# One looked-up table becomes a gathered table, and the first one-hots are made from PSUM

**Profiler page.** One profiled execution on the slowest core, in us unless ns is written; L12 is line 12 of the kernel. 1 busy time (PEld: TensorE's weight loads), 2 busy tenths in 40 slices (PEclk: granted clock), 3 DMA queues, 4 the chain that ended last, 5 costly groups with the idle time before them and its releaser, 6 DMA issues.

```text
span 102.3 us, 3552 instructions
## 1 busy us (share of the span) xinstructions
PE 94.2 (92%) x1524; PEld 80.4 (79%) x1524; DVE 59.6 (58%) x127; ACT 51.5 (50%) x100; POOL 65.9 (64%) x72
## 2 busy tenths in 40 slices
PE   3999799979999999999999999999899999999971
PEld 3878476748878889899889898798889878878950
DVE  4499897699999997799306003821402740207532
ACT  4688979669999909926002524061340526025200
POOL 4678777877877777877777777777777777000000
PEclk9999999999999999999999999999999999999999
DMA  1899999999548999921222222222122122100000
GB/s 24 240 226 340 341 335 345 347 348 333 180 157 314 359 317 246 288 61 42 48 58 72 48 61 59 53 51 58 51 58 58 51 51 56 27 6 0 6 0 1
DMA packets 8582, 14.62 MB, mean 143 GB/s; under 512 B 1861, under 2 KB 5173, under 8 KB 8567
## 3 DMA queue, kind: packets, MB, share of 16 engines
q1 hardware_dynamic: 6577, 10.32, 32.0%
q0 software_dynamic: 1984, 4.07, 15.1%
q10 hardware_dynamic: 6, 0.01, 0.0%
HBM read 14.39 MB, written 0.00 MB: 141 GB/s over the span
## 4 chain that ended last, share of the span: by engine, by line
PE 63%; ACT 9%; DMA 8%; POOL 7%; issue 6%; DVE 5%; SPq 0%; POOLq 0%; ACTq 0%; DVEq 0%
PE ps L849 12%; PE ps L873 9%; PE ps L943 7%; POOL rows L292 7%; PE ps L818 7%; DMA raw<-in_tbl 6%; PE ps L840 6%; PE ps L822 6%; PE ps L798 4%; PE ps L801 4%; PE ps L866 3%; ACT hi L380 3%; PE ps L926 3%; ACT onehot L405 2%; DMA ids_sb<-in_ids_gather 2%
## 5 line engine op out<-in xcount | busy, mean ns | idle before, releaser
L292 POOL DMA_INDIRECT rows<-in_gather_tables,index x62 | 64.9, 1046 | 19.9 <-issue 17.7
L798 PE MATMUL ps<-onehot,hi 128*128 128x512 f32 (+4 forms) x60 | 23.4, 398 | 1.8 <-DVE onehot L562 1.2
L801 PE MATMUL ps<-onehot,lo 128*128 128x512 f32 (+4 forms) x60 | 22.8, 386 | 0.2 <-DVE lo L545 0.2
L431 ACT ACTIVATE feat<-ps 128x384 f32<-128x384 f32 (+2 forms) x17 | 8.4, 492 | 22.3 <-PE ps L840 22.3
L562 DVE TENSOR_SCALAR onehot<-ids_rep,row_no 128x1024 fp32r<-128x1024 int32 (+2 forms) x28 | 17.1, 658 | 2.5 <-ACT ids_rep L370 1.3
L818 PE MATMUL ps<-onehot,hi 128*128 128x256 f32 (+1 forms) x64 | 16.6, 297 | 0.2 <-DVE onehot L578 0.2
L798 PEld LDWEIGHTS ps<-onehot,hi 128*128 128x128 f32 (+2 forms) x60 | 11.7, 195 | 5.7 <-DVE onehot L562 2.7
L822 PE MATMUL ps<-onehot,lo 128*128 128x256 f32 (+1 forms) x64 | 15.7, 282 | 0.0
L545 DVE TENSOR_TENSOR lo<-raw,hi 128x1024 fp32r<-128x1024 f32 (+2 forms) x17 | 14.6, 870 | 1.3 <-ACT hi L380 0.7
L849 PE MATMUL ps<-feat 128*26 128x26 f32 x1024 | 13.2, 191 | 0.9 <-ACT feat L431 0.4
L849 PEld LDWEIGHTS ps<-feat 128*26 128x26 f32 x1024 | 10.9, 103 | 3.9 <-issue 1.9
(11 more groups left out here) (60 smaller groups left out, 92.2 us busy)
## 6 DMA issues: line engine op xcount, KB each, us to landing
raw<-in_tbl SPq DMA_DIRECT2D x8, 448.0 KB
ids_rep<-in_ids_oh SPq DMA_DIRECT2D x4, 512.0 KB, 6.6
rows<-in_gather_tables,index POOLq DMA_INDIRECT x62
w_pairs_sb<-in_w_pairs SPq DMA_DIRECT2D x1, 702.0 KB
raw<-in_tbl SPq DMA_DIRECT2D x3, 192.0 KB
raw<-in_tbl SPq DMA_DIRECT2D x4, 128.0 KB, 2.7
raw<-in_tbl SPq DMA_DIRECT2D x2, 256.0 KB, 4.8
w_dense_sb<-in_w_dense SPq DMA_DIRECT2D x1, 512.0 KB
```

Source lines behind the costliest of these rows:

```text
L292: pool.indirect_dma_start(out=rows[:, u % ROW_BUFS, m, :], out_offset=None, in_=gather_tables, in_offset=bass.IndirectOffsetOnAxis(ap=inde ...
L798: nc.tensor.matmul(out, hi[0:k, RING_AT[i] + c], matrix, start=(c == 0), stop=False)
L801: last = nc.tensor.matmul(out, lo[0:k, RING_AT[i] + c], matrix, start=False, stop=(c == CHUNKS[i] - 1))
```

**Starting point.**

| what | before |
|---|---|
| median of 3 runs | 103.9 us (103.62 to 104.65) |
| the profiled execution: its own time, its span | 104.12 us, 102.3 us |
| granted TensorE clock | 1.00 |
| busy: PE, PE weight load, DVE, ACT, POOL | 94.2, 80.4, 59.6, 51.5, 65.9 us |
| gathers on POOL | 62, mean 1046 ns |
| chain that ended last, by engine | PE 63%, ACT 9%, DMA 8%, POOL 7%, issue 6%, DVE 5% |
| HBM read | 14.39 MB |

**Computes.**

```python
e = jnp.stack([tbl_0[ids[:, 0]], ..., tbl_25[ids[:, 25]]], axis=1)   # 512 x 26 x 128
combined = jnp.concatenate([dense[:, None, :], e], axis=1)           # 512 x 27 x 128
gram = jnp.einsum('bfd,bgd->bfg', combined, combined)
z = jnp.concatenate([dense, gram[:, iu, ju]], axis=1)                # the 351 pairs f < g
h = jnp.concatenate([z, dense], axis=1)
h = jnp.maximum(h @ W_top1 + b_top1, 0.0)                            # 607 -> 512
h = jnp.maximum(h @ W_top2 + b_top2, 0.0)                            # 512 -> 256
y = h @ W_top3                                                       # 256 -> 1
```

**Patch.** Table 0 leaves the lookups and is gathered for all ids: ten tables are looked up and sixteen gathered, 64 gathers in place of 62, four in every tile's first unit. Group 1 is table 5 alone. TensorE spreads the first table's ids a second time, into bank 4, and DVE makes the first two one-hots from there; ACT's copy serves the later ones. The orders on the queues are written anew: loads, ACT, DVE's waits for gathers (26 in place of 27), and on TensorE the units 5 and 6 and, near the end, layer 2 of tile 2 and the units 18 and 19.

```diff
-ONEHOT = [2, 0, 5, 3, 4, 9, 10, 17, 18, 20, 22]
-SHARED = 1
+ONEHOT = [2, 5, 3, 4, 9, 10, 17, 18, 20, 22]
-GROUPS = [(0,), (1, 2), (3, 4), (5, 6)]
-PAIRS_OF_LAST = [(7, 8), (9, 10)]
+GROUPS = [(0,), (1,), (2, 3), (4, 5)]
+PAIRS_OF_LAST = [(6, 7), (8, 9)]
...
-GATHERED.insert(3, ONEHOT[SHARED])
...
-UNIT_DMAS = [NWIDE, NWIDE, NWIDE - 1, NWIDE - 1]
...
-    UNITS.append((tile, None, 0, UNIT_DMAS[tile]))
+    UNITS.append((tile, None, 0, NWIDE))
...
-        ps_ids = [ps[:, 6], ps[:, 7], ps[:, 3]]
+        ps_ids = [ps[:, 6], ps[:, 7]]
+
+        ps_first_ids = ps[:, 4]
...
             for k in range(3):
                 load_table(1, k)
-                load_table(2, k)
...
             high_part(0, 2)
             copy_ids(1)
-            copy_ids(2)
             high_part(1, 0)
-            high_part(2, 0)
...
+            def first_one_hots(n):
+
+                dve.wait_ge(first_ids_spread, 1)
+                for c in range(n):
+                    nc.vector.tensor_scalar(onehot_of(0, c), ps_first_ids, row_no[:, 0, c:c + 1], None,
+                                            ALU.is_equal).then_inc(onehot_ready, 1)
+                dve.wait_ge(ids_rep_ready, 1)
...
-            one_hots(0, 0, 2)
+            first_one_hots(2)
...
             let_gathers_in(4)
             low_part(1, 0)
             one_hots(1, 0, 1)
-            low_part(2, 0)
...
-            let_gathers_in(27)
+            let_gathers_in(26)
             last_one_hots(1, 0, 8)
...
-                        b = slice(HALF_B if i == SHARED else 0, B)
-                        matrix, out = onehot[0:k, (GROUP_START[g] + c) % OH_BUFS, j, b], ps_lookup[g][:, j, b]
+                        matrix, out = onehot[0:k, (GROUP_START[g] + c) % OH_BUFS, j], ps_lookup[g][:, j]
...
+            spread_first_ids()
             for i in range(SPREAD):
                 spread_ids(i)
             warm_up(2)
             lookup(0, 0, 8)
-            lookup(1, 0, 5)
+            lookup(1, 0, 10)
             unit_transpose(0)
-            lookup(1, 5, 10)
+            lookup(2, 0, 4)
             unit_transpose(1)
-            lookup(2, 0, 8)
+            lookup(2, 4, 8)
             unit_transpose(2)
...
             unit_transpose(17)
+            layer1_second_half(2)
             gram_products(3, 0)
+            layer2(2, 0, 2)
             unit_transpose(18)
+            layer2(2, 2, 4)
             gram_products(3, 1)
-            layer1_second_half(2)
+            unit_transpose(19)
             gram_products(3, 2)
-            unit_transpose(19)
-            layer2(2, 0, 2)
             unit_transpose(20)
             last_layer1_dense(2)
             gram_products(3, 3)
-            layer2(2, 2, 4)
```

More of the change, by code:

```diff
@@ L15 @@
 E = Q // R
-ONEHOT = [2, 0, 5, 3, 4, 9, 10, 17, 18, 20, 22]
-SHARED = 1
+ONEHOT = [2, 5, 3, 4, 9, 10, 17, 18, 20, 22]
 NOH = len(ONEHOT)
-ROWS = [1000] + [1250] * 2 + [1000] * 8
-GROUPS = [(0,), (1, 2), (3, 4), (5, 6)]
-PAIRS_OF_LAST = [(7, 8), (9, 10)]
+ROWS = [1000, 1250] + [1000] * 8
+GROUPS = [(0,), (1,), (2, 3), (4, 5)]
+PAIRS_OF_LAST = [(6, 7), (8, 9)]
 LAST = PAIRS_OF_LAST[0] + PAIRS_OF_LAST[1]
 HALF_B = B // 2
-CHUNKS = [8] + [10] * 2 + [8] * 8
+CHUNKS = [8, 10] + [8] * 8
 LAST_K = [rows - P * (chunks - 1) for rows, chunks in zip(ROWS, CHUNKS)]
@@ L35 @@
 HALF_START = [GROUP_START[-1], GROUP_START[-1] + LAST_CHUNKS]
-PIECES = [[(0, 2), (2, 4), (4, 8)]] + [[(0, 2), (2, 6), (6, 10)]] * 2 + [[(0, 8)]] * 8
+PIECES = [[(0, 2), (2, 4), (4, 8)]] + [[(0, 2), (2, 6), (6, 10)]] + [[(0, 8)]] * 8
 PIECE_ORDER = [(i, k) for g in GROUPS + PAIRS_OF_LAST for k in range(len(PIECES[g[0]])) for i in g]
 OH_BUFS, ID_BUFS = 8, 3
-SPREAD = 3
+SPREAD = 2
 OUT_GROUPS = len(GROUPS)
@@ L61 @@
 LOOKUPS = ONEHOT
-LAST_SLOT = LAST[0] - 1
-IN_SLOTS = ONEHOT[:SHARED] + ONEHOT[SHARED + 1:LAST[0]] + [ONEHOT[pair[j]] for j in range(2) for pair in PAIRS_OF_LAST]
+LAST_SLOT = LAST[0]
+IN_SLOTS = ONEHOT[:LAST[0]] + [ONEHOT[pair[j]] for j in range(2) for pair in PAIRS_OF_LAST]
 SLOTS = [t + 1 for t in IN_SLOTS] + [0] + [t + 1 for t in GATHERED]
-DENSE_SLOT = NOH - 1
+DENSE_SLOT = NOH
 DMAS = NGA // PER_DMA - 1
@@ L70 @@
 GATHER_SLOT = WIDE_SLOT + NWIDE
-SHARED_SLOT = WIDE_SLOT + NWIDE - 1
-UNIT_DMAS = [NWIDE, NWIDE, NWIDE - 1, NWIDE - 1]
-assert DMAS == NWIDE - 1
 ROW_BUFS = 7
@@ L114 @@
 ACT_CHUNKS = {0: 1, 1: 2, 2: 2, 3: 1}
-PACED = 27
+PACED = 26
 UNITS = []
 for tile in range(TILES):
-    UNITS.append((tile, None, 0, UNIT_DMAS[tile]))
+    UNITS.append((tile, None, 0, NWIDE))
     for r in range(R):
@@ L215, in tower @@
                                                                    sem("ids_spread"), sem("ids_rep_ready"))
+        first_ids_spread = sem("first_ids_spread")
         ids_rep_landed = [sem(f"ids_rep_landed{g}") for g in range(len(GROUPS) + len(PAIRS_OF_LAST))]
@@ L241, in columns @@
         def columns(g):
-            return slice(HALF_B if SHARED in GROUPS[g] else 0, len(GROUPS[g]) * B)
+            return slice(0, len(GROUPS[g]) * B)
         def ids_of(g):
@@ L332, in _ @@
                 load_table(1, k)
-                load_table(2, k)
             sp.wait_ge(ids_real_ready, 1)
             load_ids(2)
+            load_table(2, 0)
+            sp.dma_start(dense_sb[:, :, :], dense.rearrange("(t p) d -> p t d", p=P)).then_inc(dense_landed, 16)
             load_table(3, 0)
-            sp.dma_start(dense_sb[:, :, :], dense.rearrange("(t p) d -> p t d", p=P)).then_inc(dense_landed, 16)
+            load_ids(3)
             load_table(4, 0)
-            load_ids(3)
             load_table(5, 0)
+            load_ids(4)
             load_table(6, 0)
-            load_ids(4)
             load_table(7, 0)
+            load_ids(5)
             load_table(8, 0)
-            load_ids(5)
             load_table(9, 0)
-            load_table(10, 0)
             sp.dma_start(w1_dense_sb[:, :, :], w1_dense.rearrange("(k p) n -> p k n", p=P)).then_inc(w1_landed, 16)
@@ L369, in copy_ids @@
                 act.wait_ge(ids_spread, i + 1)
-                nc.scalar.activation(ids_rep[:, (i + 1) // 2, (i + 1) % 2 if i else 0, :], ps_ids[i],
+                nc.scalar.activation(ids_rep[:, i, 0, :], ps_ids[i],
                                      ACT.Copy).then_inc(ids_rep_ready, 1)
@@ L386, in lookup_evacuate @@
                     step = nc.scalar.activation(slot_of_all_rows(a, 0, B), ps_lookup[g][:, 0], ACT.Copy)
-                elif SHARED in GROUPS[g]:
-                    nc.scalar.activation(slot_of_all_rows(SHARED_SLOT, HALF_B, B), ps_lookup[g][:, 0, HALF_B:B], ACT.Copy)
-                    step = nc.scalar.activation(slot_of_all_rows(a + 1, 0, B), ps_lookup[g][:, 1], ACT.Copy)
                 else:
@@ L479, in _ @@
             high_part(1, 1)
-            high_part(2, 1)
             high_part(1, 2)
-            high_part(2, 2)
             lookup_evacuate(0)
             act_one_hot(1, 8)
+            high_part(2)
+            act_one_hot(1, 9)
             high_part(3)
-            act_one_hot(1, 9)
+            unit_evacuate(0)
             high_part(4)
-            unit_evacuate(0)
+            act_one_hot(2, 6)
             unit_evacuate(1)
             high_part(5)
-            act_one_hot(2, 6)
-            high_part(6)
             act_one_hot(2, 7)
@@ L495, in _ @@
             unit_evacuate(2)
+            high_part(6)
             high_part(7)
-            high_part(8)
             act_one_hot(3, 7)
@@ L501, in _ @@
             unit_evacuate(4)
+            high_part(8)
             high_part(9)
-            high_part(10)
             lookup_evacuate(3)
@@ L508, in _ @@
             last_evacuate(0, 1, 0, P)
-            unit_evacuate(6)
             last_evacuate(0, 0, P, HALF_B)
             last_evacuate(0, 1, P, HALF_B)
+            unit_evacuate(6)
             unit_evacuate(7)
@@ L691, in _ @@
             let_gathers_in(6)
-            low_part(2, 1)
             one_hots(1, 2, 4)
             let_gathers_in(7)
-            one_hots(1, 4, 5)
+            one_hots(1, 4, 6)
             low_part(1, 2)
             let_gathers_in(8)
-            low_part(2, 2)
-            one_hots(1, 5, 6)
+            one_hots(1, 6, 8)
             let_gathers_in(9)
-            one_hots(1, 6, 8)
+            low_part(2, 0)
             let_gathers_in(10)
+            one_hots(2, 0, 1)
             low_part(3, 0)
@@ L704, in _ @@
             let_gathers_in(11)
-            one_hots(2, 0, 1)
+            one_hots(2, 1, 3)
+            let_gathers_in(12)
+            one_hots(2, 3, 5)
+            let_gathers_in(13)
+            one_hots(2, 5, 6)
             low_part(4, 0)
[L707 to L710, removed]
             let_gathers_in(14)
-            one_hots(2, 5, 6)
             low_part(5, 0)
             let_gathers_in(15)
-            low_part(6, 0)
@@ L716, in _ @@
[L716 to L721, removed]
+            one_hots(3, 0, 2)
+            let_gathers_in(16)
+            one_hots(3, 2, 4)
+            let_gathers_in(17)
```

(29 more changed lines are left out.)

**Forecast.** It took two queues to bound the kernel, TensorE and GpSimd's gathers: TensorE's saving of 2.5 us from 103.9, mostly taken back by two more gathers, left 103.9 - 0.7 = 103.2 us, range 102.1 to 104.4.

**Outcome.** Run time went up by 2.6%.

| what | before | changed |
|---|---|---|
| median | 104.06 us (103.62 to 104.65) | 106.6 us (106.55 to 107.64) |
| ratio, 95% interval | 1 | 1.0256 (1.0209 to 1.0302): slower |
| the profiled execution: its own time, its span | 104.12 us, 102.3 us | 106.55 us, 104.7 us |
| busy: PE, PE weight load, DVE, ACT, POOL | 94.2, 80.4, 59.6, 51.5, 65.9 us | 92.4, 77.2, 57.2, 48.7, 67.1 us |
| gathers on POOL | 62, mean 1046 ns | 64, mean 1032 ns |

The account below looks back on a forecast made before the run.

Parts of the forecast that it names:

- TensorE alone would end near 101.4 us: TensorE's end without the gathers' price: 103.9 us less 2.5 us of saved work, earlier one-hots and one table less to load.
- 2.4 less 0.2 and 0.4 more: TensorE's terms: 2.4 us of table 0's matmuls saved, about 0.2 for two more transposes, perhaps 0.4 from earlier first one-hots.
- its slower case: Earlier one-hots of VectorE stretch the gathers by 1.5 us more; last rows near 91.7, time about 105.0 us; slower 0.14.
- The second half of layer 2, moved ahead of the last unit: Near the end, second-layer matmuls moved ahead of the last transpose fill part of TensorE's wait, shortening the tail some 0.2 us.
- Two more cost 2.5 us less 0.6: On GpSimd, two more gathers cost 2.5 us; less stretching beside VectorE in the first 50 us gives back 0.6.
- TensorE arrives there too early and waits: At the last unit's transpose, TensorE waits for gathered rows landing near 90.1 us; the gathers take back most of 2.5 us.
- The 2.4 us of lookups taken away: In TensorE's lookups, table 0's ten chunks, two half-width matmuls each of 0.12 us, fall away: 20 x 0.12 = 2.4 us.
- The first one-hots from PSUM, some 0.4 us sooner: At the start, VectorE compares straight from the bank without waiting for ScalarE's copy; first one-hots perhaps 0.4 us earlier.

**Why the prediction was wrong.**

The prediction gave 103.2 us, with a range of 102.1 to 104.4; it is 106.6 us. It had TensorE end 2.5 us earlier, and the two more gathers take most of that back near the end.

**What made it slower.** The main cause is two stalls of TensorE, 1.0 and 0.7 us, for want of instructions. These arrive in packets of 256, one ahead, and the change moved the packet ends. A matmul is two of these instructions (weight load and matmul); the products of pairs of features are so small (26 columns) that a half tile of them, 256 instructions, runs in 1.75 us. In the changed kernel one packet ends six matmuls behind such a half and the next one ten lookup matmuls, three transposes and 114 products later. The first is used up in 2.4 us and the second in 2.9 us, and the following packets came 1.0 us and 0.7 us too late. In the kernel before, the ends cut these halves in two, and the packets that hold most of these products held lookups as well and lasted 3.3 and 3.7 us without a stall (by counting instructions, from 45.97 to 49.25 and from there to 52.95 us).

The kernel before, with nothing but 209 filler instructions (tiny matmuls that do no work) which move its packet ends to within a few products of the changed kernel's places, took 106.62 us beside 104.19, 2.2% more (1.5 to 2.9); with 257, one whole packet and one, 104.29 beside 104.12, 0.1% more (-0.2 to 0.4). So moved ends alone cost some 2.1%, where the whole change cost 2.56%. Counted from the program's start, every such stall falls on the same place of a packet, whatever was moved: ahead of it stand 705 and 960 instructions in the changed kernel, 960 and 1216 in the kernel before with 209 more, 3009 in the changed kernel with 48 more, all of which leave 192 or 193 when divided by 256.

The step that failed is the sum itself, at "TensorE alone would end near 101.4 us": it priced TensorE's work and its waits for data, and had no term for the supply of instructions, whose two stalls are 1.7 us. (Its terms, 2.4 less 0.2 and 0.4 more, make 2.6 and not 2.5 us, and its slower case 91.6 and not 91.7; neither matters.)

**The second half of layer 2, moved ahead of the last unit.** The prediction had it fill a wait and shorten the tail by 0.2 us. It lengthened the path: behind the last products TensorE waits for VectorE and ScalarE anyway, 1.99 us from the products to the first transpose of packed pairs in both kernels, and these 0.9 us had stood there for nothing. Put back alone they brought the kernel from 106.6 to 105.98 us, 0.9 us by the ratios to the kernel before, at intervals that just touch. With the stalls' 1.7 us this makes up about the 2.5 us of the whole; the rest of the change comes to next to nothing.

**The gathers.** The mechanism was sized well and did not bind. Two more cost 2.5 us less 0.6 by the forecast; the last issue moved from 85.69 to 87.49 us, 1.8 us, and the data had landed by 89.5. But "TensorE arrives there too early and waits" did not happen: it came at 93.14 us, 3.6 us behind the data. With 40 filler instructions, which move the packet ends, and the old order near the end, the changed kernel, all 64 gathers in it, took 104.57 us beside 104.12, 0.4% more, and in neither of the two did a wait of TensorE of 0.2 us or more name gathered rows. The forecast gave a chance to a slower kernel, but by gathers stretched further; that is not how it came about, as a gather in the first 50 us took 1108 ns, less than the 1136 ns before.

**The 2.4 us of lookups taken away.** The work went, and idle time took its place. Windows from 10 to 30 us, the changed kernel and then the kernel before (busy PE, PEld, DVE, ACT, POOL):

```profile
10.00:30.00 20.00, 16.36 (x69) 11.15 (x68) 16.29 (x24) 14.72 (x18) 15.73 (x15) 1.00 0.89 285
```

```profile
10.00:30.00 20.00, 18.07 (x87) 13.48 (x87) 18.12 (x26) 17.70 (x23) 15.73 (x15) 1.00 0.91 300
```

TensorE is busy 1.7 us less, and the products begin only 0.57 us earlier, of which some 0.3 us are the transposes of unit 6, now behind them. The forecast took every microsecond of TensorE's work as one of time; in the lookups TensorE waits for one-hots (2.4 us from DVE and ACT in the changed kernel, 1.2 before). Another idle 1.07 us there, by "issue" (0.38 before), is no packet end by the count of instructions. It ends 0.1 us behind a one-hot of VectorE's, which began late for issued gathers (L293); the changed kernel:

```profile
17.71 0.75 DVE L550 TENSOR_SCALAR onehot<-ids_rep,row_no 128x1024 fp32r<-128x1024 int32 x1 [0.88 <-POOLq L293]
18.57 0.47 PE L793 MATMUL ps<-onehot,hi 128*128 128x512 f32 x1 [1.07 <-issue]
```

What holds the one-hots is not settled. Loading the fifth table ahead of 768 KB of other data took away ScalarE's wait for it, 1.40 us, and moved the first products by nothing (47.08 us with it, 47.01 without, both with 48 filler instructions and the old order near the end). VectorE's waits for issued gathers grew from 1.2 us to 2.1 us, and POOL's busy time is the same in both windows, 15.73 us. That the gathers pace VectorE, and so the one-hots, fits both; it is argued from the traces alone.

**The first one-hots from PSUM, some 0.4 us sooner.** VectorE began 0.6 us sooner (4.11 against 4.71 us), but two one-hots from PSUM took 1.41 us against 1.04 from SBUF, and ScalarE's copy of the ids, now behind one more spread, came 0.45 us later and with it the high part of the table. The first lookup matmul started at 5.58 us in place of 5.40.

**What to carry to other kernels.**

A stall by "issue" inside a loop without a wait is a sign of missing instructions: count the instructions between two such stalls, and look at the instruction queue's packets. Where hundreds of tiny matmuls stand in one row, spreading larger ones among them should help, which no run here tried; after any edit ahead of them look again where the packets end; a change should be judged with the ends moved by a filler as well, or one measures the alignment. Work that is moved out of a stretch that another engine sets is not free at its new place.

**What the runs showed of the hardware.**

A packet of 16 KB of TensorE's instructions took 0.9 to 1.4 us to move, and TensorE went on some 1.4 us behind its last byte (49.6 to 51.04, 53.5 to 54.86 us). From entering one packet to being able to enter the next it was about 3.5 us and 3.8 us in the changed kernel (47.55, counted 256 instructions back from the stall, to 51.04, and 51.04 to 54.86): by an estimate from these numbers, products alone, 256 instructions in 1.75 us, would spend half the time waiting. The Trainium skill states in "Advanced Engine Details and Errata", ISA Cache, that there are only two lines of 256 instructions. The two late packets fit that: the fetch of each began 0.8 and 1.3 us behind the first matmul of the packet ahead of it (48.35 behind 47.55, 52.3 behind 51.04).

The 3.5 us are no fixed threshold. By the same count a later packet of the changed kernel lasted 2.8 us (72.33 to 75.11) without a stall; the fetch of the packet behind it began at 72.43, only 0.1 us behind that first matmul. In the kernel before two fetches began even ahead of the first matmul of the packet in front (44.0 against 45.97 us, 77.9 against 78.55). What sets the moment of a fetch is not shown.

A stall may cost more than itself. The changed kernel with 48 filler instructions had a stall of 1.48 us in the last products and a wait of 0.85 us behind it; in the execution profiled the granted clock then fell to 0.50, and executions at a lower mean clock took up to 2.4 us longer than the one at 1.00 (108.9 against 106.5 us). With layer 2 put back into that wait, a stall of 1.44 us left the clock at 1.00 in the execution profiled. One profile of each is too few to call the cause shown, and the changed kernel without filler had an execution at 0.982 too (107.64 us).
